# Causal mask of the row maxima as 64-row products, and a small constant moved from GpSimd to VectorE

## The chip, the cores and the metric

One core of one Trainium2 chip runs the whole kernel. The metric is the device time of one execution in microseconds (us). The profile's span runs from the first to the last instruction of that core.

## The reference

The kernel computes one transformer layer in float32: causal attention with 16 heads of width 16 on two sequences of 512 rows, a residual and a layer norm, then a mixture of 8 small experts (two of them per token) with a second residual and layer norm.

```python
q, k, v = (split_heads(x @ W.T) for W in (Wq, Wk, Wv))        # x: (2, 512, 256)
scores = einsum('bhqd,bhkd->bhqk', q, k) / sqrt(16)
scores = where(triu(ones((S, S)), k=1), -inf, scores)          # causal
out = softmax(scores) @ v                                      # back to (2, 512, 256)
x = layernorm(x + out @ Wp.T)                                  # eps 1e-5 under the root
logits = x @ router_w.T                                        # top 2 of 8, weights from softmax
h = silu(x @ gate_w[e].T) * (x @ up_w[e].T)                    # 8 experts of width 96
x = layernorm(x + sum_e coeff[e] * (h @ down_w[e].T))
```

## The kernel before

Each engine runs its own instruction stream. One list, `PLAN`, names the steps of all engines in one order; every engine walks through the list and issues the steps that are its own, so the list sets each engine's order, and semaphores (`done[...]`) join the streams. Nothing is reordered at run time: an instruction that waits holds up all later ones of its engine. The list was written out by hand.

**Attention.** The 16 heads of 2 sequences make 8 groups of 4 heads (`G`), taken one after the other, two in flight. For each group the scores are made twice. Pass 1 (`S1`, lines 731 to 759) makes scores with queries on the partitions, only to find each query's maximum: VectorE reduces them (`MX`, line 571), TensorE transposes the 16 columns of maxima (`NM`, line 763), ScalarE and VectorE split the negated maxima in a high and a low part (`NH`, `NL`), and SyncE writes these by DMA (`NE`, `ND`, line 321) into spare rows of the stacked operand of pass 2. Pass 2 (`S2`, line 778) makes the scores again with keys on the partitions and the maximum already taken off, ScalarE exponentiates (`EX`, lines 454 and 457), GpSimd zeroes the part above the diagonal (`PM`, line 372), and TensorE multiplies by V (`PV`, line 794).

**Row halves.** The operands of the scores are stacks of high and low parts, 64 rows for one head; `stack[n]` holds one head in rows 0 to 63 and another in rows 64 to 127. Each score product therefore uses 64 rows of the array, and two of them (`a` = 0 and 1) go to two banks of a PSUM unit. Three units of two banks each take the scores of both passes in turn (`UNIT_OF`).

**Units of pass 1.** A group has five units. Units 0 and 1 hold 512 columns a bank (the last block of 128 queries of one head pair), units 2 and 3 hold 384 and 128 columns (two blocks), unit 4 holds the second block of both pairs. Each block ends with the 128 by 128 tile on the diagonal, and a unit's diagonal tiles lie side by side at its end, or at the end of each half in unit 4.

**The mask of pass 1.** After a unit's scores, two more products (lines 752 and 756) add the mask in PSUM: the stationary operand is the bfloat16 identity `ident_b` on all 128 rows, the moving one is `mask`, which is 0 up to the diagonal and -1e30 above it, 128 columns for units 0 and 1 and 256 for the others. The last one of the two signals `done["S1"]`. `mask`, `ident` and `ident_b` are made by GpSimd at the start (lines 340 to 346), each instruction waiting for the one before; the first unit waits for them by `IDENT_MADE`.

**Fills.** GpSimd also issues the DMAs that move projected rows into the stacks (`FI`, line 301). Those of later groups overwrite the stacks of earlier ones and wait for the DMA of an earlier group's maxima. `GL` (line 380) makes low parts of the expert weights on GpSimd; its first one waits for the fills 3 to 5.

**Norms.** For two row blocks at a time VectorE makes the statistics (line 532) and joins them to mean and variance `mv` (line 535, `norm_stats`, steps `YT` and `YS`). GpSimd then adds 1e-5 into `var_eps` (line 364), waits for itself, and raises to the power -1/2 into `rstd` (line 365, steps `RS` and `RZ`). VectorE applies them (line 541, `LN` and `LZ`).

After the attention come the gates and ups of the experts (`GG`, `GP`, line 868) and the downs (`DN`, line 898), 128-row products.

Of the kernel before, what the change touches and what calls it, by code (L numbers as in the profile page):

```python
# [7 lines left out]
BF16 = mybir.dt.bfloat16  # L8
U32 = mybir.dt.uint32
ALU = mybir.AluOpType  # L10
# [3 lines left out]
P = 128  # L14
B, S, D = 2, 512, 256
# [9 lines left out]
EPS = 1e-5  # L25
SCALE = HD ** -0.5
MASKED = -1e30

HALF = P // 2
# [13 lines left out]
PV_ORDER = [0, 1, 3, 2]  # L43
MASK_NEEDS = [1, 3, 3, 4]

IDENT_MADE = 5
ROWS_SET = IDENT_MADE + 1
CONSTS = ROWS_SET + 2
CONSTS_ALL = CONSTS + E + 8
# [117 lines left out]
def layer_kernel(nc, xT_d, x_d, wqk_d, wv_d, wp_d, wr_d, wgu_d, wd_d, out_d):  # L167
    with ExitStack() as ctx:
        def sb(name, shape, dt=F32):
            return ctx.enter_context(nc.sbuf_tensor(name, shape, dt))  # L170

        def sem(name):
            return ctx.enter_context(nc.semaphore(name))
# [35 lines left out]
        mv = sb("mv", [P, 2 * B * NT, 2])  # L209
        var_eps = sb("var_eps", [P, 2 * B * NT])  # L210
# [14 lines left out]
        coefT = qk[0][0:2 * E, 3, :, :]  # L225
        ident = sb("ident", [P, P])
        ident_r = sb("ident_r", [P, P], F32R)
        ident_b = sb("ident_b", [P, P], BF16)
        mask = sb("mask", [P, 2, P], BF16)
        spread = attnT[0:2 * E].rearrange("p k n -> p (k n)")[:, 0:EI]  # L230
        spread_r = sb("spread_r", [2 * E, EI], F32R)
# [18 lines left out]
        ld_wv = sem("ld_wv")  # L250
        consts = sem("consts")
        later = sem("later")
        pool_own = sem("pool_own")
        dve_own = sem("dve_own")
        warm_set = sem("warm_set")
        rows_set = sem("rows_set")
# [73 lines left out]
        def _(pool):  # L330
            made = 0

            def make(ins):

                nonlocal made
                made += 1
                ins.then_inc(consts, 1)
                pool.wait_ge(consts, made)

            make(nc.gpsimd.memset(mask[:, :], 0.0))  # L340
            make(nc.gpsimd.affine_select(out=mask[:, :], in_=mask[:, :], compare_op=ALU.is_ge, fill=MASKED, base=0,
                                         pattern=[[0, 2], [-1, P]], channel_multiplier=1))
            make(nc.gpsimd.memset(ident[:, :], 0.0))
            make(nc.gpsimd.affine_select(out=ident[:, :], in_=ident[:, :], compare_op=ALU.not_equal, fill=1.0, base=0,
                                         pattern=[[-1, P]], channel_multiplier=1))
            make(nc.gpsimd.tensor_copy(ident_b[:, :], ident[:, :]))
            assert made == IDENT_MADE
            make(nc.gpsimd.memset(stack[1][:, :, 1].bitcast(F32), 0.0))
            assert made == ROWS_SET
            make(nc.gpsimd.memset(vv[:, :, :, HD:HD + 1], 1.0))  # L350
            make(nc.gpsimd.memset(vv[:, :, :, HD + 1:VW], 0.0))
            assert made == CONSTS
            own = 0

            def then(ins):

                nonlocal own
                own += 1
                ins.then_inc(pool_own, 1)
                pool.wait_ge(pool_own, own)  # L360

            def inverse_deviation(n):

                then(nc.gpsimd.tensor_scalar(var_eps[:, n:n + 2], mv[:, n:n + 2, 1], EPS, None, ALU.add))  # L364
                return nc.gpsimd.tensor_tensor(rstd[:, n:n + 2], var_eps[:, n:n + 2], minus_half[:, 0:2], ALU.pow)

            for step, g, u in PLAN:
                if step == "PM":
                    after(pool, "EX", g, MASK_NEEDS[u])
                    j = PV_ORDER[u]  # L370
                    v = pt[:, g % 2, :, SEG[j]:SEG[j] + P]
                    nc.gpsimd.affine_select(out=v, in_=v, compare_op=ALU.is_ge, fill=0.0, base=0,  # L372
                                            pattern=[[0, QH], [1, P]], channel_multiplier=-1).then_inc(done["PM"], 1)
# [16 lines left out]
                elif step == "ZS":  # L390
                    n, side = KC + u // 2, u % 2
                    nc.gpsimd.memset(stack[n][:, :, side].bitcast(F32), 1.0 - side).then_inc(later, 1)
                elif step == "KO":
# [5 lines left out]
                    for n in range(2):  # L399
                        v = spread[:, :].rearrange("p (e i) -> p e i", e=E)  # L400
                        make(nc.gpsimd.affine_select(out=v, in_=v, compare_op=ALU.not_equal, fill=0.5, base=-E * n,
                                                     pattern=[[-1, E], [0, I]], channel_multiplier=1))
# [116 lines left out]
        def _(dve):  # L519
            own = 0  # L520
# [8 lines left out]
            def norm_stats(n, src):  # L529

                for i in range(n, n + 2):
                    last = nc.vector.bn_stats(stats[:, i, :], src[i - n])
                then(last)
                for i in range(n, n + 2):
                    last = nc.vector.bn_aggr(mv[:, i, :], stats[:, i, :])  # L535
                return last

            def norm_apply(n, src):

# [13 lines left out]
            for step, g, u in PLAN:  # L553
# [6 lines left out]
                elif step == "MX":  # L560
                    after(dve, "S1", g, u)
                    p, blocks = UNITS1[u]
                    scores = unit[UNIT_OF["S1", g, u]]
                    for t, col in blocks:
# [6 lines left out]
                        last = nc.vector.tensor_reduce(to, src, axis=AX.X, op=ALU.max)  # L571
# [8 lines left out]
                elif step == "ON":  # L580
                    m = bank[7][:, :].rearrange("p (t h c) -> p t h c", t=NT, h=QH)
# [4 lines left out]
                    q = g % NQ  # L586
# [18 lines left out]
                elif step == "RK":  # L605
                    m = bank[7][:, 0:NT * 2 * E].rearrange("p (t n) -> p t n", t=NT)
# [3 lines left out]
                    for t in range(NT):  # L610
                        last = nc.vector.max(top[:, t, :], lg[:, t, :])
                    then(last)
                    nc.vector.tensor_tensor(gap[:, :], top[:, :, 0], top[:, :, 1], ALU.subtract).then_inc(done["RK"], 1)
                    for t in range(NT):
                        last = nc.vector.max_index(topi[:, t, :], top[:, t, :], lg[:, t, :])
# [4 lines left out]
                    for n in range(2):  # L620
                        last = nc.vector.tensor_tensor(is_best[:, n], iota_e[:, :].unsqueeze(1).to_broadcast([P, NT, E]),
                                                       topf[:, :, n:n + 1].to_broadcast([P, NT, E]), ALU.is_equal)
                    then(last)
                elif step == "RW":
# [3 lines left out]
                    for n, c in ((0, c1), (1, coef)):  # L628
                        last = nc.vector.tensor_tensor(c[:, :, :], is_best[:, n], wsel[:, :, n:n + 1].to_broadcast([P, NT, E]),
                                                       ALU.mult)  # L630
# [45 lines left out]
        def _(pe):  # L676
# [23 lines left out]
            for step, g, u in PLAN:  # L700
                if step == "PJ":
                    n, k = divmod(u, 2)
# [10 lines left out]
                    else:  # L713
                        dst = bank[misc_index((step, g, u))]
                    nc.tensor.matmul(dst[:, :], wqk[:, n // 2, n % 2, k, :], xT[:, k, g * S:g * S + S],  # L715
                                     start=(k == 0), stop=(k == KC - 1)).then_inc(done["PJ"], 1)
                elif step == "VP":
                    m = u % 2
# [8 lines left out]
                    for k in range(KC):  # L727
                        last = nc.tensor.matmul(dst[:, m * D:m * D + D], xT[:, k, t * P:t * P + P], wv[:, k, :],  # L728
                                                start=(k == 0), stop=(k == KC - 1))
                    last.then_inc(done["VP"], 1)  # L730
                elif step == "S1":

                    p, blocks = UNITS1[u]
                    scores = unit[UNIT_OF[step, g, u]]
# [5 lines left out]
                    for t, col in blocks:  # L740
                        w = P * (t + 1)
                        for q in range(2) if p is None else (p,):
                            for a in range(2):
                                rows, h = slice(HALF * a, HALF * a + HALF), 2 * (g % 2) + q
# [1 line left out]
                                nc.tensor.matmul(scores[:, a, to:to + w], stack[g // 2][rows, h, 1, t * P:t * P + P],  # L746
                                                 stack[g // 2][rows, h, 0, 0:w], start=(to == 0), stop=False,
                                                 skip_group_check=True)
                    for a in range(2):
                        if p is None:  # L750
                            diag = scores[:, a, :].rearrange("p (q n) -> p q n", q=2)[:, :, P:2 * P]
                            last = nc.tensor.matmul(diag, ident_b[:, :], mask[:, :, :], start=False, stop=True,
                                                    skip_group_check=True)
                        else:
                            n = len(blocks)
                            last = nc.tensor.matmul(scores[:, a, S - n * P:S], ident_b[:, :],  # L756
                                                    mask[:, 0:n, :].rearrange("p q n -> p (q n)"), start=False, stop=True,
                                                    skip_group_check=True)
                    last.then_inc(done["S1"], 1)
                elif step == "NM":  # L760
# [4 lines left out]
                elif step == "S2":  # L765
                    p, blocks = UNITS2[u]
                    scores = unit[UNIT_OF[step, g, u]]
# [4 lines left out]
                    for j, col in blocks:  # L772
                        w = S - P * j
                        for q in range(2) if p is None else (p,):
                            for a in range(2):
                                rows, h = slice(HALF * a, HALF * a + HALF), 2 * (g % 2) + q
                                to = col if p is not None else q * w
                                last = nc.tensor.matmul(scores[:, a, to:to + w], stack[g // 2][rows, h, 0, j * P:j * P + P],  # L778
                                                        stack[g // 2][rows, h, 1, j * P:S], start=True, stop=True)
# [157 lines left out]
```

## Time and profile before

| what | value |
|---|---|
| runs | 188.26, 194.23 and 235.61 us; median 194.23 us |
| the profiled execution | 188.2 us, span 186.4 us |
| TensorE busy (products) | 170.7 us, 92% of the span |
| VectorE, ScalarE, GpSimd busy | 118.7, 80.8 and 79.5 us |
| the chain that ended last | TensorE 75%, DMA 8%, GpSimd 5%, ScalarE 3%, VectorE 3% |
| mean granted TensorE clock | 0.990 |

Busy time is when an instruction of the engine is in flight. Products of TensorE overlap, and the profile models their ends, so a full row of busy time doesn't mean that the array is full of work. The weight loads (PEld) are listed apart from the products (PE). The chain is followed back from the last instruction of the kernel to what released each step.

### The profile page before, as it was taken

The page shows a single profiled execution, that of the slowest core. Times are in us where ns is not written, and L with a number is a line of the kernel's source. Part 1 is how long each engine was busy: PE and PEld are TensorE (multiplying, and loading weights), DVE is VectorE, ACT ScalarE, POOL GpSimd, SP SyncE. Part 2 cuts the span into 40 slices and gives each one's busy share as a digit, 9 for nine tenths or more (in the row PEclk, how much of TensorE's full clock was granted, in tenths as well). Part 3 has the DMA queues.
Part 4 walks back from the last instruction along what each step waited for, and adds up shares of the span by engine and source line. Part 5 has one row for each costly group of instructions (what it writes and reads, how often), then busy time and mean ns, then how long its engine had stood idle before and what let it go on. Part 6 is the DMA issues. An engine that isn't in the chain of part 4 may idle for free.

```text
span 186.4 us, 2983 instructions
## 1 busy us (share of the span) xinstructions
PE 170.7 (92%) x1107; PEld 104.7 (56%) x1107; DVE 118.7 (64%) x238; ACT 80.8 (43%) x124; POOL 79.5 (43%) x126
## 2 busy tenths in 40 slices
PE   6699998997996999999889999999999999999960
PEld 1353644542543444565444455567888878886850
DVE  6624887767786597758966844354962768455454
ACT  2132211476878485734588648434041431222110
POOL 7419987376184993322592403712520025000012
PEclk9999999999999999999999999999999999999995
DMA  4988900288063000000000000000000001100002
GB/s 101 391 354 307 356 16 2 108 262 307 12 231 110 4 7 0 7 0 0 7 0 0 2 5 0 0 0 4 0 2 0 0 4 56 57 0 0 4 0 113
DMA packets 4765, 13.17 MB, mean 71 GB/s; under 512 B 784, under 2 KB 1040, under 8 KB 4752
## 3 DMA queue, kind: packets, MB, share of 16 engines
q0 software_dynamic: 2144, 7.87, 12.1%
q1 hardware_dynamic: 2176, 4.33, 6.4%
q10 hardware_dynamic: 432, 0.79, 1.2%
q8 instruction: 9, 0.15, 0.3%
q14 instruction: 4, 0.03, 0.0%
HBM read 5.51 MB, written 1.05 MB: 35 GB/s over the span
## 4 chain that ended last, share of the span: by engine, by line
PE 75%; DMA 8%; POOL 5%; ACT 3%; issue 3%; DVE 3%; SPq 1%; DVEq 0%; ACTq 0%; POOLq 0%
PE unit L868 17%; PE unit L898 9%; PE bank L794 9%; PE unit L778 6%; PE unit L746 5%; PE bank L728 4%; PE bank L819 4%; PE bank L715 4%; PE unit L715 3%; DMA early<-xT_dram 3%; DMA stack<-qk 3%; PE unit L756 3%; PE bank L879 2%; PE bank L868 2%; DMA stack<-nm_lo 2%
## 5 line engine op out<-in xcount | busy, mean ns | idle before, releaser
L571 DVE TENSOR_REDUCE mx<-unit 128x2 f32<-128x1024 f32 (+3 forms) x56 | 48.9, 913 | 13.9 <-PE unit L756 12.0
L454 ACT ACTIVATE pt<-unit 128x1024 f32<-128x1024 f32 x32 | 32.2, 1024 | 10.7 <-PE unit L778 10.6
L868 PE MATMUL unit<-stack,qk 128*128 128x512 f32 x126 | 34.8, 409 | 0.5 <-DVE early L651 0.5
L372 POOL TENSOR_SCALAR_AFFINE_SELECT pt<-pt 128x512 f32<-128x512 f32 x32 | 20.6, 675 | 30.4 <-ACT pt L454 27.6
L868 PEld LDWEIGHTS unit<-stack,qk 128*128 128x128 f32 x126 | 22.1, 188 | 7.5 <-issue 2.7
L794 PE MATMUL bank<-pt,vv 128*32 128x512 f32 (+3 forms) x256 | 22.6, 442 | 3.5 <-POOL pt L372 3.4
L778 PE MATMUL unit<-stack 64*128 64x512 f32 (+3 forms) x128 | 20.1, 371 | 0.4 <-ACT pt L454 0.4
L746 PE MATMUL unit<-stack 64*128 64x512 f32 (+3 forms) x128 | 18.6, 348 | 0.6 <-ACT pt L454 0.4
L778 PEld LDWEIGHTS unit<-stack 64*128 64x128 f32 x128 | 10.1, 184 | 11.9 <-issue 7.8
L301 POOL DMA_DIRECT2D stack<-qk x18 | 11.8, 813 | 10.3 <-ACT qk L434 6.3
L364 POOL TENSOR_SCALAR var_eps<-mv 128x2 f32<-128x2 f32 x8 | 1.9, 235 | 33.5 <-DVE mv L535 33.5
L898 PE MATMUL unit<-stack 128*128 128x256 f32 x120 | 16.1, 285 | 0.0
L898 PEld LDWEIGHTS unit<-stack 128*128 128x128 f32 x120 | 15.4, 190 | 0.9 <-DVE stack L663 0.2
L746 PEld LDWEIGHTS unit<-stack 64*128 64x128 f32 x128 | 10.2, 185 | 9.9 <-issue 7.8
L659 DVE SCALAR_TENSOR_TENSOR early<-bank,early 128x512 f32<-128x512 f32 x12 | 8.3, 691 | 10.1 <-PE bank L879 10.0
L651 DVE TENSOR_TENSOR early<-unit,early 128x512 f32<-128x512 f32 x12 | 8.3, 691 | 6.5 <-PE unit L868 6.3
L794 PEld LDWEIGHTS bank<-pt,vv 128*32 128x32 f32 x256 | 5.6, 108 | 11.2 <-POOL pt L372 5.3
L388 POOL TENSOR_TENSOR stack<-early,stack 128x512 fp32r<-128x512 f32 x5 | 6.5, 1299 | 11.5 <-ACT stack L516 11.5
L457 ACT ACTIVATE pt<-unit 128x1024 f32<-128x1024 f32 x8 | 8.2, 1026 | 6.5 <-PE unit L778 6.5
L756 PE MATMUL unit<-mask,ident_b 128*128 128x128 bf16 (+1 forms) x64 | 10.8, 251 | 0.0
L516 ACT CAST stack<-early 128x512 fp32r<-128x512 f32 x10 | 6.2, 620 | 9.2 <-DVE early L659 9.0
L380 POOL TENSOR_TENSOR qk<-early,qk 128x256 fp32r<-128x256 f32 x12 | 8.6, 748 | 3.3 <-DMA stack<-qk 3.3
(111 smaller groups left out, 239.8 us busy)
## 6 DMA issues: line engine op xcount, KB each, us to landing
stack<-qk POOLq DMA_DIRECT2D x12, 256.0 KB, 2.8
stack<-qk POOLq DMA_DIRECT2D x6, 512.0 KB, 5.0
early<-wgu_dram POOLq DMA_DIRECT2D x4, 384.0 KB, 4.5
x<-x_dram SPq DMA_DIRECT2D x2, 512.0 KB, 7.9
out_dram<-x SPq DMA_DIRECT2D x4, 256.0 KB, 2.2
wd_raw<-wd_dram SPq DMA_DIRECT2D x1, 768.0 KB, 9.6
early<-wqk_dram ACTq DMA_DIRECT2D x2, 256.0 KB, 5.7
early<-xT_dram SPq DMA_DIRECT2D x1, 512.0 KB, 7.5
```

The source lines that it names most:

```text
L301: pool.dma_start(stack[2 * b + c][n:P:PARTS, heads, :, :].bitcast(F32), src.bitcast(F32)).then_inc(filled[g], 16)
L372: nc.gpsimd.affine_select(out=v, in_=v, compare_op=ALU.is_ge, fill=0.0, base=0, pattern=[[0, QH], [1, P]], channel_multiplier=-1).then_inc ...
L380: nc.gpsimd.tensor_tensor(gu_lo[:, k, cols], gu_raw[:, k, cols], gu_hi[:, k, cols].bitcast(F32), ALU.subtract).then_inc(done["GL"], 1)
L454: nc.scalar.activation(p[:, :, u % 2, PT_AT[u]:PT_AT[u] + 512], scores[:, :, :], ACT.Exp, scale=SCALE).then_inc(done["EX"], 1)
L571: last = nc.vector.tensor_reduce(to, src, axis=AX.X, op=ALU.max)
L715: nc.tensor.matmul(dst[:, :], wqk[:, n // 2, n % 2, k, :], xT[:, k, g * S:g * S + S], start=(k == 0), stop=(k == KC - 1)).then_inc(done["P ...
L746: nc.tensor.matmul(scores[:, a, to:to + w], stack[g // 2][rows, h, 1, t * P:t * P + P], stack[g // 2][rows, h, 0, 0:w], start=(to == 0), s ...
L756: last = nc.tensor.matmul(scores[:, a, S - n * P:S], ident_b[:, :], mask[:, 0:n, :].rearrange("p q n -> p (q n)"), start=False, stop=True, ...
L778: last = nc.tensor.matmul(scores[:, a, to:to + w], stack[g // 2][rows, h, 0, j * P:j * P + P], stack[g // 2][rows, h, 1, j * P:S], start=T ...
L794: last = nc.tensor.matmul(pv_bank[32 * h:32 * h + VW, j * P:S], vv[:, g // NQ * NT + j, g % NQ * QH + h, :], pt[:, g % 2, 2 * (h % 2) + h ...
L868: last = nc.tensor.matmul(dst[:, :], w[:, k, col:col + P], x1T[:, part, b, k, :], start=(k == 0 and w is gu_lo), stop=(k == KC - 1 and w i ...
L898: last = nc.tensor.matmul(y_bank[b][u][:, t % 2 * D:t % 2 * D + D], h_hl[c][:, part, t * P:t * P + P], wd_hl[:, w, c, :], start=(c == 0 an ...
```

## The change

The two mask products of a unit become four. Each has 64 rows, like the scores: the half `a` of the rows goes to bank `a`. The 128 queries of a diagonal tile are split in two halves `n`; `ident_b[rows, n, :]` sends the 64 rows to the queries of half `n`, and `mask[rows, n, ...]` holds the mask of those queries. For `n` = 0 the moving operand has all 128 columns of a diagonal tile, for `n` = 1 only the last 64 (the first 64 are never masked there), and one operand is repeated over the tiles of a unit. GpSimd makes the two new constants in eight instructions, where it made the old ones in five. The addition of 1e-5 goes from GpSimd into VectorE's `norm_stats`, after a wait of VectorE for its own result.

```diff
-IDENT_MADE = 5
+IDENT_MADE = 8
...
-        ident_b = sb("ident_b", [P, P], BF16)
+        ident_b = sb("ident_b", [P, 2, P], BF16)
         mask = sb("mask", [P, 2, P], BF16)
...
-            make(nc.gpsimd.memset(mask[:, :], 0.0))
-            make(nc.gpsimd.affine_select(out=mask[:, :], in_=mask[:, :], compare_op=ALU.is_ge, fill=MASKED, base=0,
-                                         pattern=[[0, 2], [-1, P]], channel_multiplier=1))
+            make(nc.gpsimd.memset(mask[:, :, :], 0.0))
+            make(nc.gpsimd.memset(ident_b[:, :, :], 0.0))
             make(nc.gpsimd.memset(ident[:, :], 0.0))
+            for n in range(2):
+                v = mask[n * HALF:n * HALF + HALF]
+                make(nc.gpsimd.affine_select(out=v, in_=v, compare_op=ALU.is_ge, fill=MASKED, base=0,
+                                             pattern=[[HALF, 2], [-1, P]], channel_multiplier=1))
+                v = ident_b[:, :, :].rearrange("p s (m n) -> p (s m) n", m=2)[:, 0:4:3, :]
+                make(nc.gpsimd.affine_select(out=v, in_=v, compare_op=ALU.not_equal, fill=1.0, base=-HALF * n,
+                                             pattern=[[0, 2], [-1, HALF]], channel_multiplier=1))
             make(nc.gpsimd.affine_select(out=ident[:, :], in_=ident[:, :], compare_op=ALU.not_equal, fill=1.0, base=0,
                                          pattern=[[-1, P]], channel_multiplier=1))
-            make(nc.gpsimd.tensor_copy(ident_b[:, :], ident[:, :]))
...
             def inverse_deviation(n):
-                then(nc.gpsimd.tensor_scalar(var_eps[:, n:n + 2], mv[:, n:n + 2, 1], EPS, None, ALU.add))
                 return nc.gpsimd.tensor_tensor(rstd[:, n:n + 2], var_eps[:, n:n + 2], minus_half[:, 0:2], ALU.pow)
...
                     last = nc.vector.bn_aggr(mv[:, i, :], stats[:, i, :])
-                return last
+                then(last)
+                return nc.vector.tensor_scalar(var_eps[:, n:n + 2], mv[:, n:n + 2, 1], EPS, None, ALU.add)
...
-                    for a in range(2):
-                        if p is None:
-                            diag = scores[:, a, :].rearrange("p (q n) -> p q n", q=2)[:, :, P:2 * P]
-                            last = nc.tensor.matmul(diag, ident_b[:, :], mask[:, :, :], start=False, stop=True,
-                                                    skip_group_check=True)
-                        else:
-                            n = len(blocks)
-                            last = nc.tensor.matmul(scores[:, a, S - n * P:S], ident_b[:, :],
-                                                    mask[:, 0:n, :].rearrange("p q n -> p (q n)"), start=False, stop=True,
+                    for n in range(2):
+                        for a in range(2):
+                            rows = slice(HALF * a, HALF * a + HALF)
+                            if p is None:
+                                diag = scores[:, a, :].rearrange("p (q m n) -> p q m n", q=2, m=2)[:, :, 1, n * HALF:]
+                            else:
+                                diag = scores[:, a, S - len(blocks) * P:S].rearrange("p (q n) -> p q n", n=P)[:, :, n * HALF:]
+                            moving = mask[rows, n:n + 1, n * HALF:].to_broadcast([HALF, diag.shape[1], P - n * HALF])
+                            last = nc.tensor.matmul(diag, ident_b[rows, n, :], moving, start=False, stop=(n == 1),
                                                     skip_group_check=True)
```

## Rows read from the trace of the kernel before

**Rows 1.** The page, part 1: busy us of each engine, share, instructions.

```profile
PE 170.7 (92%) x1107; PEld 104.7 (56%) x1107; DVE 118.7 (64%) x238; ACT 80.8 (43%) x124; POOL 79.5 (43%) x126
```

**Rows 2.** Stages: stretch, length, PE PEld DVE ACT POOL busy (instructions), PEclk, DMA, GB/s.

```profile
18.50:45.00 26.50, 24.80 (x151) 13.06 (x150) 20.75 (x27) 10.44 (x17) 19.50 (x34) 1.00 0.49 167
...
60.00:75.00 15.00, 14.59 (x142) 6.75 (x142) 10.69 (x15) 8.86 (x13) 11.53 (x18) 1.00 0.01 3
...
115.00:150.00 35.00, 35.00 (x211) 26.51 (x211) 19.57 (x58) 12.97 (x21) 10.71 (x13) 1.00 0.00 1
```

**Rows 3.** The chain in order of time: start, us, what; 65 to 108 us.

```profile
66.22 0.23 PE unit L746 x2
66.45 0.22 PE unit L756 x2
66.67 0.43 PE unit L778 x4
...
68.87 0.99 PE bank L794 x8
...
71.29 0.32 PE unit L752 x2
...
107.69 0.79 PE bank L794 x16
```

**Rows 4.** Timeline of TensorE, products and loads, around 20 and 37 us.

```profile
20.34 0.39 PE L756 MATMUL unit<-mask,ident_b 128*128 128x256 bf16 x2
20.46 0.30 PEld L728 LDWEIGHTS bank<-early 128*128 128x128 f32 x2
...
36.91 0.18 PEld L778 LDWEIGHTS unit<-stack 64*128 64x128 f32 x2 [0.33 <-issue]
37.02 0.19 PEld L746 LDWEIGHTS unit<-stack 64*128 64x128 f32 x2
```

**Rows 5.** Groups of instructions by form: count, busy us, mean ns of one.

```profile
L868 PEld LDWEIGHTS unit<-stack,qk 128*128 128x128 f32 x126 | 22.1, 188 | 7.5 <-issue 2.7 <-DVE early L651 0.8
...
L746 PEld LDWEIGHTS unit<-stack 64*128 64x128 f32 x128 | 10.2, 185 | 9.9 <-issue 7.8 <-ACT pt L454 0.8 <-DVE mx L571 0.5
...
L756 PEld LDWEIGHTS unit<-mask,ident_b 128*128 128x128 bf16 x64 | 3.6, 97 | 7.2 <-issue 5.0
```

**Rows 6.** The chain in order of time, 36 to 62 us.

```profile
36.87 0.12 PE bank L763
...
38.92 3.65 DMA stack<-nm_lo
...
51.66 1.18 POOL stack L301 x2
52.84 5.29 DMA stack<-qk
...
60.41 1.07 PE bank L794 x8
```

**Rows 7.** GpSimd: stretch, length, busy us (instructions); and its timeline around 67 us.

```profile
58.30:69.70 11.40, 11.32 (x17) 1.00 0.02 5
...
67.61 0.66 POOL L372 TENSOR_SCALAR_AFFINE_SELECT pt<-pt 128x512 f32<-128x512 f32 x1
```

**Rows 8.** The chain in order of time, 87 to 98 us.

```profile
87.82 1.03 ACT pt L454
...
95.83 0.94 ACT pt L457
```

**Rows 9.** Timeline of GpSimd at the end, and VectorE's line 627 (min/median/max ns).

```profile
181.78 0.22 POOL L364 TENSOR_SCALAR var_eps<-mv 128x2 f32<-128x2 f32 x1
182.08 0.71 POOL L365 TENSOR_TENSOR rstd<-var_eps,minus_half 128x2 f32<-128x2 f32 x1
...
L627 DVE TENSOR_SCALAR wsel<-th x2: 161/163/165, 104.1 to 146.2; 128x4 f32<-128x4 f32 x2
```

**Rows 10.** Timeline of GpSimd at the start, with its idle time before.

```profile
13.07 5.99 POOL L301 DMA_DIRECT2D stack<-qk  x9 [6.27 <-ACT qk L434]
```

More of the change, by code:

```diff
@@ L252, in layer_kernel @@
         later = sem("later")
-        pool_own = sem("pool_own")
         dve_own = sem("dve_own")
@@ L352, in _ @@
             assert made == CONSTS
[L353 to L360, printed above, removed]
             def inverse_deviation(n):
-                then(nc.gpsimd.tensor_scalar(var_eps[:, n:n + 2], mv[:, n:n + 2, 1], EPS, None, ALU.add))
                 return nc.gpsimd.tensor_tensor(rstd[:, n:n + 2], var_eps[:, n:n + 2], minus_half[:, 0:2], ALU.pow)
```

## The prediction

> **What bounds the kernel now.** I read the page's busy times first: TensorE is in flight for 92% of the span, the next engine for 64% [rows 1]. Then the stages [rows 2]. The reader should see three kinds of time there. Between 115 and 150 us TensorE has no hole at all, and that stage has no mask in it: whatever is won before is carried through it unchanged. Between 60 and 75 us TensorE lacks 0.4 us of 15, while VectorE works 10.7 and GpSimd 11.5. Between 18 and 45 us it lacks 1.7 of 26.5, and VectorE works 20.8. The granted clock is 1.00 in all three, the 2.4 GHz level. Third I read the chain of waits piece by piece, because a shorter mask pays only where the chain runs on TensorE: it does so from the start of the scores to 36.9 us, in short parts to 51 us, and from 60.4 to 87.8 us; in between stand DMAs, and after 87.8 us other engines [rows 6, 8].
>
> **What a mask costs now.** The chain shows it well around 66 us [rows 3]. Two 64-row products of 512 columns that follow other 64-row products take 0.23 us (66.22). Then the mask of 128 columns takes 0.22, and the next 64-row work, again 512 columns for each half of the rows, takes 0.43. So the mask costs its own 0.22 us and leaves the next 64-row step 0.20 us dearer, 0.42 in all; a mask of 256 columns (71.29) has 0.32 of its own, 0.52 with the wake. The 0.23 for a pair also says that the two halves run side by side: 128 columns of a pair are 0.057 us, 256 are 0.115. The timeline splits the wake [rows 4]: between steps of the same 64 rows the next weight load starts 0.11 us into the step before (36.91, 37.02) and is hidden; behind a mask it waits until the array has run empty and is exposed, so that of the 0.20 the load is 0.11 and the drain 0.09. Before a 128-row step the mask now costs no wake: the load of line 728 starts at 20.46 while the mask that began at 20.34 still runs.
>
> **TensorE after the change.** The scores and their mask stay in one mode, and the array runs empty only where the next step isn't 64 rows. Four kinds of follower stand in the list for the 40 units.
> - 64-row steps, 21 of them. The four products take one pair of full and one of half width, and the next load (0.11) hides under the first of them and sticks out of the second: 0.115 + 0.11 = 0.225 against 0.52, saving 0.30 (14 units of 256 columns), or 0.057 + 0.11 = 0.167 against 0.42, saving 0.25 (7 units of 128).
> - PV, 6 units of 256 or 128 columns: it drains before and after the change, so only the mask shrinks, from 0.32 to 0.115 + 0.057 = 0.17: saving 0.15.
> - The transpose of maxima, 5 units: its 16 columns load quickly, the drain moves from before the mask to behind it: nothing.
> - 128-row float steps, 8 units: the drain and the load, 0.20 together, now stand behind the mask: 0.37 against 0.32, or 0.29 against 0.22; loss 0.055 or 0.07.
>
> The unknown here is the load of bfloat16 weights into 64 rows, which no row shows. The nearest rows are 97 ns for bfloat16 into 128 rows and 185 ns for float into 64 rows [rows 5]. Two of the fast kind are over in 0.11 us (3.6 us for 32 pairs), nearly in each other's shadow, and hide under any step; the slow kind, at 0.11 us of array time for each pair, would cut the savings to 0.24, 0.20 and 0.10 and raise the losses to about 0.11. I take the fast kind, because the count of rows changes little where it can be compared: float loads last 188 ns into 128 rows and 185 into 64. The Trainium skill, TensorE: Matmul & The Clock Gate, section Weight-path perf modes, states that weights are loaded fast when 128 of them stand in a row and the type isn't float32, and that row tiling needs no extra bus; by it the fast kind holds here, and the rows' 97 against 185 ns agree with its type condition.
>
> **Where the savings reach the end.**
> - 18 to 36.9 us: eleven units come before the second transpose of maxima (36.87), which the chain reaches on TensorE [rows 6]. By their followers they are three at 0.25, three at 0.30, four losses (0.055 twice, 0.07 twice) and one at nothing: 0.75 + 0.90 - 0.25 = 1.40 us. VectorE has slack for that: 20.8 of 26.5 us [rows 2]. The DMA of the maxima (38.92), the fills and the loads behind it start from the same event and move with it.
> - 36.9 to 60.4 us: the units of this stretch mostly vanish in waits: for that DMA, and for the fill issued at 51.66, whose landing holds GpSimd's queue and so the product at 60.41. Only the two units ahead of the exponential that releases that fill count: 0.25 - 0.055 = 0.20 us.
> - 60.4 to 65 us: nothing. GpSimd is busy 11.32 of 11.4 us after that landing [rows 7], and it gates PV.
> - 65 to 87.8 us: ten units, 2 at 0.25, 4 at 0.30, 1 at 0.15, one at nothing, two losses (0.055, 0.07): 1.73 us. GpSimd allows nearly all: its masking at 67.61 ends 68.27 and its product starts 68.87, so 0.6 us could go there, where I want 0.55 [rows 3, 7]. VectorE's maxima are late next (10.7 of 15 us). I take off 0.1: 1.63 us.
> - 87.8 to 98 us: nothing; the chain alternates with exponentials (87.82, 95.83) [rows 8], which run when their scores are there and take 1.0 us each.
>
> **The constant of the variances.** GpSimd's addition took 0.22 us, and the power started 0.30 after the addition's start (181.78, 182.08) [rows 9]. VectorE's nearest operation, line 627, lasts 0.16 us; the wait for its own result costs some 0.03. For VectorE, which has both pairs of row blocks in one queue at the end, each addition puts about 0.19 us before the next statistics; for the power it is 0.05 to 0.10 sooner. The two at the end net to 0.19 - 0.10 = 0.09 us late. The bounds are 0.1 sooner, if VectorE's step hides wholly, and 0.4 later, if both of its steps stand in line. The other six lie under TensorE's full row, in stages where VectorE is busy 56% [rows 2]; without that cover each would cost 0.19 us.
>
> **GpSimd's eight constants** for five cost nothing: GpSimd idles 6.27 us before its first fill (13.07), whose operand isn't there sooner [rows 10]. The three more, at 0.2 to 0.4 us each, fit in that; the clearing of rows queued behind them has the same slack.
>
> **The sum.** 1.40 + 0.20 + 1.63 - 0.09 = 3.14 us. From the profiled execution's 188.2 us this gives 185.1. That execution stands at the fastest of the three runs shown (188.26), 6 us under their median, 194.23, which one outlier pulls; my number is for such an undisturbed run. With the slow loads the same sum is 0.86 + 0.14 + 1.13 - 0.09, about 2.0: 186.2. About 2% (3.8 us) is what a measurement tells from no change.
>
> **Rivals.**
> - *The whole saving arrives* (chance 0.15). All forty units add up to 14 x 0.30 + 7 x 0.25 + 6 x 0.15 - 8 x 0.06 = 6.4 us: 181.8. For it: the waits of 36 to 60 us start from TensorE's steps. Against: GpSimd's full row and the landing before it [rows 6, 7]. Most likely in part, 182 to 184.
> - *It is absorbed* (0.14). The units are shared with VectorE and ScalarE; if their steps (1.03 us for an exponential [rows 8]) come late as soon as TensorE gains some tenths a group, only the early 1.4 us or less stays: 186.8 to 188.2. The same time would follow if the two halves didn't run side by side, against the 0.23 of 66.22.
> - *Issue becomes the bound: slower* (0.09). Each unit has two more products and two more loads. In 60 to 75 us TensorE took 142 products in 15 us, 106 ns each with its load [rows 2]; the change adds 18 for the nine units there. Should 106 ns be the floor of its queue, the 13 units from 60 to 87.8 us cost 26 x 0.106 = 2.8 us and save nothing, against 1.6 won before (the stage up to 45 us, 151 products in 26.5 us, isn't near such a floor): 188.2 + 2.8 - 1.6 + 0.1 = 189.5. It decides once the floor lies above 15/160 = 94 ns. Against it stand 16 products in 0.79 us, 49 ns each (107.69) [rows 3], though in a short burst. The Trainium skill, same page, section Wait — 56ns, not 53.3ns?, gives about 62 ns of sequencer time per product when decoding is done in software; by it four mask products last 0.25 us and the sum falls to about 1.7 us, 186.5. The 49 ns speak against that figure here.
>
> **How the numbers follow.** The forecast has 0.62, about 184.2 to 186.4 with both kinds of load. The range of 8 in 10 leaves out the far half of the whole saving and the slower end: 182.8 to 188.6. Faster by over 2% is under 184.4: most of the first rival and the forecast's edge, 0.29. Slower by over 2% is above 192, beyond the price of the issue rival: 0.05, for a mechanism that I haven't priced. The rest, 0.66, is within 2%.
>
> **What the profile would show.** If right: behind a mask the next 64-row step takes 0.23 us in the chain instead of 0.43, its load starts inside the mask, and the four mask products take 0.09 or 0.17 us; the second transpose of maxima comes about 1.4 us sooner; the product now at 60.41 comes 1.6 us sooner; the stage from 100 us on is unchanged but for its start; the power at the end starts 0.1 us after its statistics sooner, and the last store 0.1 later against them. Wrong would be: loads of the mask near 185 ns, a hole before each mask (another drain), TensorE idle without a releaser, or new waits on VectorE's maxima between 65 and 87 us.

## The result and the profile after

The changed kernel takes 186.85 us (median of four runs, 186.22 to 187.83); the kernel before takes 191.98 in the median of its four, 188.26 at its fastest. It varies more from run to run (in a later series of 17 runs 187.95 to 194.02, median 189.90, the five above 191.9 us at a mean granted clock of 0.957 to 0.980, the others at 0.989 or more), so the ratio rests on the undisturbed runs of both: 0.9879, with an interval of 0.9832 to 0.9927. That is 1.2% less time; the forecast was 185.1 us, 3.1 us below the profiled execution of before. The profiled execution after took 186.22 us, 2.0 us less, with a span of 184.4.

The page after: busy times, and the granted clock in 40 slices.

```profile
PE 166.2 (90%) x1187; PEld 105.6 (57%) x1187; DVE 119.4 (65%) x246; ACT 80.7 (44%) x124; POOL 78.1 (42%) x121
...
PEclk9999999999999699999999999999999999999997
```

Against [rows 1] TensorE has 80 products more and is in flight for 4.5 us less. The one 6 in the row of the clock is new. Five starts of TensorE's weight loads in the two timelines divide the span where the prediction's sum divides it (all in us; PV is the product with V):

| from | to | before, us | after, us | saved | forecast |
|---|---|---|---|---|---|
| start of the span | first scores | 18.61 | 18.77 | -0.17 | 0 |
| first scores | second transpose of maxima | 17.89 | 16.42 | 1.46 | 1.40 |
| that transpose | PV of the third group, at 60.41 before | 23.92 | 23.69 | 0.23 | 0.20 |
| that PV | last PV of the group, at 65.15 before | 4.74 | 5.80 | -1.07 | 0 |
| that last PV | scores at 87.27 before | 22.13 | 20.62 | 1.51 | 1.63 |
| those scores | end of the span | 99.15 | 99.14 | 0.01 | -0.09 |

Five rows came as forecast, to about 0.2 us; the fourth took a third of the gain. Its windows, first of before, then of after (columns as in [rows 2]), with the stages of [rows 2]:

```profile
60.41:65.15 4.74, 4.74 (x48) 2.09 (x48) 2.43 (x4) 1.77 (x3) 4.74 (x8) 1.00 0.01 3
```

```profile
18.50:45.00 26.50, 23.57 (x197) 13.52 (x196) 21.26 (x28) 11.00 (x18) 20.90 (x35) 1.00 0.52 179
...
58.88:64.69 5.81, 5.80 (x53) 2.94 (x54) 2.62 (x4) 1.75 (x3) 5.54 (x9) 0.71 0.00 0
60.00:75.00 15.00, 14.95 (x168) 8.55 (x166) 12.05 (x17) 10.12 (x14) 10.56 (x17) 0.90 0.01 4
115.00:150.00 35.00, 35.00 (x204) 26.97 (x204) 19.88 (x61) 11.68 (x20) 9.77 (x9) 1.00 0.00 1
```

TensorE is in flight without a hole in both, but the granted clock is 0.71 instead of 1.00. Slices of 1 us of TensorE alone show where (busy, clock, DMA, GB/s):

```profile
57.00:58.00 1.00, 0.00 (x0) 1.00 0.00 0
58.00:59.00 1.00, 0.11 (x4) 1.00 0.00 0
59.00:60.00 1.00, 1.00 (x8) 0.72 0.00 0
60.00:61.00 1.00, 1.00 (x10) 0.50 0.00 0
61.00:62.00 1.00, 1.00 (x14) 0.50 0.00 0
62.00:63.00 1.00, 1.00 (x12) 0.57 0.00 0
63.00:64.00 1.00, 1.00 (x18) 1.00 0.00 0
```

The clock is full while TensorE waits, falls to its lower level (0.50, 1.2 GHz) half a microsecond after the work is back, and stays there almost to 63 us. TensorE's last work ahead of the wait and the first product behind it, with the wait in brackets, of before and of after:

```profile
57.89 0.66 PE L803 MATMUL bank<-ident,ot 128*128 128x128 f32 x4
60.41 1.07 PE L794 MATMUL bank<-pt,vv 128*32 128x512 f32 x8 [1.86 <-POOL pt L372]
```

```profile
55.45 0.66 PE L799 MATMUL bank<-ident,ot 128*128 128x128 f32 x4
58.89 1.45 PE L790 MATMUL bank<-pt,vv 128*32 128x512 f32 x8 [2.78 <-POOL pt L367]
```

TensorE waited 1.86 us there before the change and 2.78 us after it, and the eight products behind it, the same in both, took 1.07 and 1.45 us. Why the wait is longer is in the chain after:

```profile
49.69 1.18 POOL stack L301 x2
50.87 5.75 DMA stack<-qk
...
56.84 1.40 POOL qk L375 x2
58.24 0.60 POOL pt L367
58.89 1.45 PE bank L790 x8
60.33 0.73 PE unit L742 x4
61.06 0.35 PE unit L753 x4
...
65.75 0.23 PE unit L742
65.98 0.11 PE unit L753 x4
66.09 0.32 PE unit L774 x4
...
68.93 0.43 PE unit L742 x4
...
69.59 2.43 DVE mx L567 x3
72.06 0.28 PE bank L759
```

The fill is issued 1.97 us sooner than in [rows 6] (49.69 for 51.66) but lands in 5.75 us where it took 5.29; behind it stand two of GpSimd's low parts of the weights (L375) and the masking that PV waits for, as before. TensorE's own work ahead of that PV ends 2.44 us sooner (56.11 us, for 58.55), and nothing filled the time. Around 66 us the same places as in [rows 3] show what the change does where the clock is full: the mask of 128 columns takes 0.11 instead of 0.22 and the four products behind it 0.32 instead of 0.43. That is 0.22 saved, forecast 0.25.

Three groups of instructions by form (as [rows 5]), and the start of the scores in TensorE's timeline (as [rows 4]):

```profile
L753 PEld LDWEIGHTS unit<-mask,ident_b 64*128 64x128 bf16 x160 | 4.8, 97 | 4.6 <-issue 3.1
...
L742 PEld LDWEIGHTS unit<-stack 64*128 64x128 f32 x128 | 10.7, 193 | 9.7 <-issue 6.5 <-ACT pt L449 2.1 <-DVE mx L567 0.7
...
L532 DVE TENSOR_SCALAR var_eps<-mv 128x2 f32<-128x2 f32 x8 | 1.4, 170 | 0.3
```

```profile
19.12 0.12 PEld L753 LDWEIGHTS unit<-mask,ident_b 64*128 64x128 bf16 x4 [0.16 <-issue]
19.12 0.26 PE L753 MATMUL unit<-mask,ident_b 64*128 64x128 bf16 x4
19.19 0.19 PEld L742 LDWEIGHTS unit<-stack 64*128 64x128 f32 x2
```

The loads of the mask's weights are of the fast kind (97 ns), and the next scores' load (19.19) starts 0.07 us into the mask's products: no drain is left between them.

### The profile page after: what moved, and what is told of

Read it like the earlier page. It is cut to its first block, busy times and chain, and to the rows that moved or that the text cites. A ratio compares the mean times of both kernels' runs of the same rounds, so it can differ in the third digit from the quotient of the medians.

```text
span 184.4 us, 3149 instructions
## 1 busy us (share of the span) xinstructions
PE 166.2 (90%) x1187; PEld 105.6 (57%) x1187; DVE 119.4 (65%) x246; ACT 80.7 (44%) x124; POOL 78.1 (42%) x121
## 4 chain that ended last, share of the span: by engine, by line
PE 73%; DMA 6%; POOL 6%; DVE 5%; issue 4%; ACT 4%; DVEq 0%; ACTq 0%; POOLq 0%
PE unit L864 17%; PE unit L894 9%; PE bank L790 8%; PE unit L774 5%; PE unit L742 4%; PE bank L724 4%; PE bank L815 4%; PE bank L711 4%; PE unit L711 3%; DMA early<-xT_dram 3%; DMA stack<-qk 3%; PE bank L875 3%; POOL pt L367 2%; PE bank L864 2%; PE unit L753 2%
## 5 line engine op out<-in xcount | busy, mean ns | idle before, releaser
L790 PE MATMUL bank<-pt,vv 128*32 128x512 f32 (+3 forms) x256 | 23.1, 449 | 4.8 <-POOL pt L367 4.8
L360 POOL TENSOR_TENSOR rstd<-var_eps,minus_half 128x2 f32<-128x2 f32 x8 | 5.7, 717 | 36.5 <-DVE var_eps L532 36.5
L742 PEld LDWEIGHTS unit<-stack 64*128 64x128 f32 x128 | 10.7, 193 | 9.7 <-issue 6.5
L774 PEld LDWEIGHTS unit<-stack 64*128 64x128 f32 x128 | 10.5, 190 | 9.6 <-issue 5.7
L753 PE MATMUL unit<-mask,ident_b 64*128 64x128 bf16 (+2 forms) x160 | 12.8, 238 | 0.0
L375 POOL TENSOR_TENSOR qk<-early,qk 128x256 fp32r<-128x256 f32 x12 | 8.5, 732 | 3.8 <-DMA stack<-qk 3.8
```

What stands on the lines that cost most here:

```text
L375: nc.gpsimd.tensor_tensor(gu_lo[:, k, cols], gu_raw[:, k, cols], gu_hi[:, k, cols].bitcast(F32), ALU.subtract).then_inc(done["GL"], 1)
L753: last = nc.tensor.matmul(diag, ident_b[rows, n, :], moving, start=False, stop=(n == 1), skip_group_check=True)
L790: last = nc.tensor.matmul(pv_bank[32 * h:32 * h + VW, j * P:S], vv[:, g // NQ * NT + j, g % NQ * QH + h, :], pt[:, g % 2, 2 * (h % 2) + h ...
```

## The experiments

"From the first scores" is the time from the start of the first scores' load to the end of the span. It leaves out how long the inputs took to arrive, which moves that start by up to 2 us from profile to profile (18.4 to 20.5 us); the spans that were expected don't allow for that. It is 167.81 us for the kernel before and 165.67 for the changed one.

**The mask alone.** The change without the moved constant: `tensor_scalar(var_eps, ...)` stays on GpSimd.

> Only the mask products change; the 1e-5 stays with GpSimd. If the added step of VectorE costs what I summed (0.09 us, all at the end), this is 0.1 us faster than the whole change: a profiled span near 184.3 against 184.4 us, with the clock at half for 3.4 us behind the long wait of TensorE, as after the whole change. Rival: VectorE's step also costs in the attention, where VectorE is nearly on time; then this run is 0.3 us or more faster than the whole change.

Measured: ratio 0.9875 (0.9832 to 0.9918), 165.50 us from the first scores, and the fall of the clock at the same place:

```profile
58.00:63.00 5.00, 4.58 (x40) 0.66 0.00 0
```

The mean clock was 0.975 to 0.987 in each of its six runs. The mask makes the whole difference, and brings the fall with it. The rival, 0.3 us or more from VectorE's step in the attention, isn't seen: the 0.17 us between this profile and the changed kernel's arise ahead of that PV (39.91 us from the first scores, for 40.11), where no norm is made yet.

**The constant alone.** The mask as before, the addition on VectorE.

```diff
-                then(nc.gpsimd.tensor_scalar(var_eps[:, n:n + 2], mv[:, n:n + 2, 1], EPS, None, ALU.add))
+                then(last)
+                return nc.vector.tensor_scalar(var_eps[:, n:n + 2], mv[:, n:n + 2, 1], EPS, None, ALU.add)
```

> Only the 1e-5 goes to VectorE; the mask stays in 128-row products. By the sum the span grows by 0.1 us (within 0 to 0.4): 186.4 to 186.8 us, no fall of the clock before the last microseconds. Rival: the shorter way to the power gains at the end, and the span falls by 0.1 us. The end alone, from the last down product to the last instruction, tells the two apart.

Measured: ratio 0.999 (0.995 to 1.003). From the start of the last product of the expert layers to the issue of the last store it took 3.83 us, before 3.78: 0.05 us lost, forecast 0.09, too little for the times to show. From the third group's first PV to that last product the two are equal, 119.63 us and before 119.65. The span, 188.3 us, missed the 186.4 to 186.8 expected: the first scores started 1.5 us later than in the kernel before, and the last store took 0.4 us longer to land.

**The wait filled.** The changed kernel, with 18 products of 256 columns, read by nobody, ahead of that PV, so that TensorE works while it waits. They write the bank that PV then starts anew, so the wait for that bank's last reader moves ahead of them.

```diff
+FILLERS = 18
...
+                    if g >= 1 and u == 0:
+                        after(pe, "OC", g - 1, 0)
+                    if g == 2 and u == 0:
+                        for _ in range(FILLERS):
+                            nc.tensor.matmul(pv_bank[:, 0:2 * P], ident_b[:, 0, :], mask[:, :, :], start=True, stop=True,
+                                             skip_group_check=True)
```

> The whole change, and 18 products of 256 columns (about 1.9 us at full clock) into the idle bank of PV while TensorE waits for group 2's first masked block; the next real product there clears the bank. Theory: the clock falls because TensorE stands idle longer than before in that wait (2.8 us against 1.9), and the 3.4 us at half clock behind it cost 1.1 to 1.5 us. Then the clock stays at 1.00 from 57 to 64 us, the span falls to 182.9 to 183.4 us and the time to about 185 us. Rival: GpSimd's row of low parts and masks holds PV behind the wait anyway, at any clock; then the clock stays up but the span stays within 0.3 us of 184.4. Second rival: the narrower mask products themselves lower the clock; then it falls in spite of the filling.

Measured: ratio 0.9818 (0.9763 to 0.9874); span 183.8, 165.39 us from the first scores. Windows of TensorE:

```profile
36.00:38.90 2.90, 1.39 (x22) 1.00 0.56 131
39.00:42.30 3.30, 3.30 (x22) 0.50 0.90 333
59.00:63.00 4.00, 3.56 (x46) 1.00 0.00 0
...
59.13:63.80 4.67, 4.36 (x54) 1.00 0.00 0
```

```profile
59.13 1.06 PE L795 MATMUL bank<-pt,vv 128*32 128x512 f32 x8 [0.66 <-POOL pt L368]
```

The stage from that PV to the group's last now takes 4.67 us at full clock, against 5.80 in the changed kernel: the 1.1 us are the clock's. But the profiled execution had another fall, behind the waits of 36 to 39 us, which the changed kernel's hadn't, and lost some 0.7 us there (26.31 us from the first scores to the third transpose of maxima, for 25.57); the time I had expected was missed for it. The interval of the times overlaps the changed kernel's, so it is the stage that shows what the clock costs, and not the times.

**The wait made longer in the kernel before.** The opposite test: the old mask, with one, then two subtractions of 0.7 us on GpSimd ahead of the low parts that stand before the masking. The edit with one:

```diff
+                    for i in range(1 if u == 0 else 0):
+                        nc.gpsimd.tensor_tensor(extra[:, i, :], gu_raw[:, k, cols], gu_hi[:, k, cols].bitcast(F32), ALU.subtract)
```

> The kernel before, with its 128-row mask, and one more subtraction of GpSimd into unused space ahead of the first low part, so that TensorE's wait before group 2's first PV grows from 1.9 to about 2.6 us. Theory: the length of the wait brings the clock down, whatever the mask. Then the profile shows a stretch at half clock behind the wait, and the span is 0.7 us longer by the subtraction and about 1 us by the clock: 188.1. Rival: the narrower mask products bring it down; then the clock stays at 1.00 there and the span is 187.1 us.

> As the run with one more subtraction, with two of them: the wait is about 3.3 us. Theory: half clock behind it in every run, span near 188.8 us from the start time of the kernel before. Rival (mask products): clock 1.00, span 187.8 us.

Measured with one: TensorE's wait became 2.46 us, and the clock fell with the old mask too:

```profile
62.06 0.64 PE L797 MATMUL bank<-pt,vv 128*32 128x512 f32 x4 [2.46 <-POOL pt L373]
```

```profile
59.00:63.00 4.00, 1.53 (x14) 1.00 0.01 2
63.70:67.00 3.30, 3.30 (x24) 0.50 0.00 0
```

From the first scores it took 169.79 us in this profile, 1.98 more than before, for 0.7 us of work: the PV came 0.51 us later, and the stage behind it took 6.22 us for 4.74. The ratio is 1.0078 (1.0029 to 1.0127); of the six runs behind it three have no fall (clock 0.996 to 0.997). With two, the wait was 3.14 us and the clock fell again (span 190.5, 170.42 us from the first scores), and its mean was 0.962 to 0.982 in all four runs, which came apart too far for a ratio (190.96 to 194.99 us).

A profile without a fall has a mean clock of 0.989 or more. Counting runs at 0.987 or less: 5 of 17 of the kernel before in this series, 7 of 10 with one subtraction, 4 of 4 with two, and 10 of 10 of the changed kernel and the mask alone. Where in a run the clock fell, only its profile tells. So the fall doesn't need the new mask: a longer wait at that place makes it more frequent, and in both profiles it came behind that wait, some 1.6 and 1.1 us after the work was back (read from slices of 1 us).

**The wait taken away.** GpSimd's twelve low parts are moved behind the first three of the third group's four masks in the order of the steps, in the changed kernel and in the one before (the lists are shortened here).

```diff
-... NE.3.0 GL.0.0 NL.3.0 PV.1.3 MX.4.1 GL.0.1 ...
-... PV.2.0 GL.0.3 EX.2.3 ON.1.0 GL.0.4 ... PV.2.1 GL.0.5 ...
+... NE.3.0 NL.3.0 PV.1.3 MX.4.1 ...
+... PV.2.0 EX.2.3 ON.1.0 ... PV.2.1 GL.0.0 GL.0.1 GL.0.2 ...
```

> The whole change, and the list moved: GpSimd's twelve low parts of the expert weights (GL), of which the first waits for the fills 3 to 5, come behind the masks of group 2 instead of before and between them. Theory: TensorE's wait of 2.8 us before group 2's first PV is only this queue; without it the wait falls under 1 us, the clock stays at 1.00, and the 2.8 us come back at least in half on top of the 1.1 to 1.5 us of the clock: span 180 to 182 us. Rival: another engine or the next group's fills hold TensorE within a few microseconds, and only the clock's share comes back: 183 to 183.4 us.

> The kernel before with the list moved as for the run with the low parts later. If the wait of TensorE is the queue of GpSimd, it goes here too: 1.9 us less of it, span 184.3 to 185 us. Against the moved list with the new mask (181.2) the difference is then what the mask saves where no wait takes it back: theory 3 us or a little more; rival (the mask's saving is lost to other waits as well) 2 us or less.

Measured: the changed kernel with it has a ratio of 0.9695 (0.9655 to 0.9735), 183.62 us; the kernel before with it 0.9908 (0.9878 to 0.9937), 187.66. TensorE in the first of them:

```profile
55.00:59.00 4.00, 4.00 (x52) 1.00 0.28 86
```

No hole, full clock. From the first scores they take 162.70 and 165.83 us; the second is 1.98 us less than the kernel before, about its whole wait of 1.86, though its span of 186.3 us missed the 184.3 to 185 expected, as its first scores started 1.9 us later. Where the wait is gone the change is worth 3.1 us between these two profiles, and not 2. That this is the sum's number is luck: the profile of the first has a fall at 39 us, which cost it 0.74 us, that of the second none, and the medians of the runs are 4.0 us apart. With the wait gone, units of 36.9 to 60.4 us pay that the sum had left out: from the second transpose of maxima to the third group's first PV the two differ by 0.37 us in spite of the fall, some 1.1 without it.

**The old mask where a 128-row step follows.** With the wait taken away, seven of the eight units that lose by the new mask, those ahead of a 128-row float step of the attention, keep the old one.

```diff
+WIDE = {s for s, t in zip(PE_PLAN, PE_PLAN[1:]) if s[0] == "S1" and t[0] in ("PJ", "VP", "OT", "Y")}
...
+                    for a in range(2 if (step, g, u) in WIDE else 0):
```

> The list moved and the new mask, but the 7 units whose next TensorE step is a 128-row float product (projections, transposes of outputs, the output projection) keep the two 128-row mask products, with constants of their own. By the sum a 64-row mask loses 0.055 or 0.07 us at each of them, of which 0.25 us before the second transpose of maxima: that transpose comes 0.2 to 0.3 us sooner after the first scores, and the span falls by 0.2 to 0.4 us. Rival: VectorE's maxima, which start from the end of the mask, eat it; no change.

Measured: ratio 0.978 (0.974 to 0.982), slower than without the edit. The stretch to the second transpose of maxima became 16.26 us for 16.43: 0.17 won. But the clock fell later on:

```profile
43.30:45.30 2.00, 0.00 (x0) 1.00 0.73 264
47.10:50.40 3.30, 3.30 (x22) 0.50 0.02 6
```

TensorE stood still there for a PV whose masking stood behind three fills, which GpSimd issues when the DMA of an earlier group's maxima has landed (42.16). The stretch from that PV to the third group's first took 13.55 us for 12.04. The clock's mean was 0.980 to 0.982 in five of its six runs; the sixth, at 0.998, took 185.36 us all the same, so that the fall alone makes these times longer isn't shown.

**The early waits filled as well.** Both versions with the wait taken away, and 16 such products in the waits of 36 to 46 us.

```diff
+FILL_AT = {("S1", 2, 2): 4, ("PV", 0, 0): 6, ("PV", 0, 2): 6}
...
+                for n in range(FILL_AT.get((step, g, u), 0)):
+                    if n == 0:
+                        after(pe, "NL", 1, 0)
+                    nc.tensor.matmul(bank[7][:, 0:2 * P], ident_b[:, 0, :], mask[:, :, :], start=True, stop=True,
+                                     skip_group_check=True)
```

> The moved list with the new mask, and 16 products of 256 columns in bank 7 in the three waits that are left between 36 and 46 us (4 ahead of the third unit of group 2's pass 1, 6 each ahead of group 0's first and third PV). Theory: what still moves the runs with the low parts later (181.1 to 182.3 us of span) is the clock falling behind these waits in some executions; filled, it stays at 1.00 until the last microseconds in all of them, and the span is 180.5 to 181.5 us. Rival: the filling (up to 1.7 us of TensorE) delays the scores and costs what the clock gives; no change against the list moved alone, or a few tenths slower.

> The same with the mask chosen by the follower. Without falls of the clock its 0.17 us before the second transpose of maxima, seen in the run without filling, and 0.1 us more behind 78 us should show in the span from the first scores on: 0.2 to 0.3 us less than the filled run with 64-row masks everywhere. Rival: waits take it back; the two spans from the first scores are equal within 0.1 us.

Measured: 0.9684 (0.9634 to 0.9735) with the new mask everywhere, 0.9735 (0.9693 to 0.9777) with the old one kept in seven units; no fall in either profile, 162.27 and 162.35 us from the first scores. Against what was expected, the clock was not held in every run: two of the six with the new mask everywhere have a mean of 0.980. The filling gives nothing over the version without it (0.9695) that these runs could tell, and the 0.17 us of the mixed mask are gone by the third group's first PV, 37.73 us from the first scores for 37.56, behind a wait for the same DMA. The best version is the change with the low parts later, with or without filling: 3.1% faster than the kernel before.

## Why the prediction was off

The time itself, 186.85 us, lies inside the range of 182.8 to 188.6; what failed is a step of the mechanism, and it cost a third of the forecast gain. The step that failed is "60.4 to 65 us: nothing". It took GpSimd's queue for the gate and TensorE's wait before that PV for free, and carried the granted clock of 1.00 from the stages of before into the kernel after. In the profile after, GpSimd still gates the PV at 58.89, but the wait ahead of it is 0.92 us longer, the clock falls behind it, and the stage costs 1.07 us more. By its own terms the step was right up to the clock: filled, the stage takes 4.67 us, for 4.74 before. The Trainium skill, TensorE: Matmul & The Clock Gate, section HAM oscillation — how this bites in real kernels, describes a burst of products that starts at half rate because the engine waited for data ahead of it. The rows of 0.50 behind the wait of 2.78 us agree that a wait leads to half rate, but not on the start: the clock was still full for the first half microsecond behind it.

Shown by the runs: that the stage's loss is the clock's (the wait filled), that a longer wait at that place makes the fall more frequent without the new mask (7 of 10 runs with 0.7 us more of GpSimd's work, 5 of 17 without), and that the change is worth 3 to 4 us where the wait is gone. The 0.92 us themselves can be read off: TensorE's work ahead of that PV ends 2.44 us sooner, the fill is issued 1.97 sooner, and lands 0.46 slower. So one half is what TensorE saves between the fill's issue and the PV, which the prediction let "vanish in waits", and the other half the slower landing. The landing is hardly chance: it took 5.56 to 5.75 us in the three profiles with the new mask and this order of steps, and 5.21 to 5.32 in the four with the old mask. What slows it (other transfers at the sooner time, say) was not tested.

The other terms:
- The early units, 1.40 forecast, gave 1.46 in the first stretch. The loads are fast (97 ns), the unknown that was decided by the row it was nearest to. The loss before a 128-row step measured 0.056 us behind a mask of 256 columns (0.055 forecast): from the start of the last scores' load to the next float load it is 0.499 us (19.722 to 20.221), before 0.443 (20.019 to 20.462). Behind a mask of 128 columns it measured 0.03 us in the same way, where 0.07 was forecast.
- The two units behind them, 0.20 forecast, gave 0.23 by luck: counted from the second transpose of maxima the fill is issued 0.68 us sooner, and the slower landing took 0.46 of it. More of that stretch's units paid than the two.
- 65 to 87.8 us gave 1.51 for 1.63. VectorE's maxima were late next, as foreseen: at 69.59 they stand 2.43 us in the chain, ahead of the transpose at 72.06. A 64-row follower saved 0.22 where 0.25 was forecast (65.98, 66.09).
- The stage from 87.8 us on is unchanged; the constant cost 0.05 us for 0.09, and its 170 ns on VectorE lie beside other work everywhere but at the end (the 119.63 us for 119.65). The 56% by which the prediction argued that holds for two of the six other additions only (132 and 134 us); around the others VectorE is busy 70% (84 to 115 us) and 60% (150 to 175 us), and they were covered there too.
- *The whole saving arrives*: no; it took moving GpSimd's work to get past 184 us. *It is absorbed*: no; of the 1.73 us summed for 65 to 87.8 us 1.51 arrived. *Issue becomes the bound*: no. TensorE took 168 products in 14.95 us, 89 ns each, partly at half clock, which is under the 94 ns from which that rival decides. The 62 ns a product that the Trainium skill, TensorE: Matmul & The Clock Gate, section Wait — 56ns, not 53.3ns?, gives for decoding in software would make four mask products 0.25 us. They took 0.11 (65.98), so the trace doesn't show that price.

The places named for being wrong (slow loads, holes before the mask, new waits on the maxima) were the right ones to look at for the mask; none of them asked what the clock does when TensorE has less to do ahead of a wait whose end moves less.

Open: what makes the clock fall behind some waits and not behind others. In the profiles it didn't fall behind 1.86 us of wait, and fell behind 2.46, 2.78 and 3.14; but a fall near 39 us came in two profiles (the wait filled, the low parts later) and not in that of the changed kernel, which has the same steps and waits up to there (0.66 and 0.91 us). One at 47 us came behind 2.07 us of wait. By its mean clock the kernel before has falls too, in 5 of 17 runs.

## What to carry to other kernels

Before you book a saving on TensorE, find the next wait of TensorE that starts sooner and whose end doesn't move as far: the saving lengthens it, and where the wait is a long one already (here 1.86 us), price a stretch at the lower clock behind it (here 1.1 us, a third of the gain). Then look for what ends that wait, which may be cheap to move: here GpSimd's low parts of later weights stood ahead of a masking, and moving them gave 1.9% on top of the change's 1.2 (0.9695 / 0.9879 = 0.981). A clock of 1.00 in the profile of before belongs to that execution and that schedule; it is no constant.

## What the hardware showed that was not expected

- With the clock at its lower level, 64-row work took 1.7 times its time: four products of scores took 0.73 us at 60.33 and 0.43 at full clock (68.93 in the chain after). The lower level came when TensorE was already busy again, not in the wait.
- Filler products that nobody reads cost nothing in the wait before that PV: 0.66 us of it were left behind 18 of them, and the stage then took 4.67 us, for 4.74 in the kernel before at full clock.
- One more instruction of 0.7 us on GpSimd, ahead of a masking that TensorE waits for, cost 1.98 us from the first scores in the profiled execution.
